# An eight-core decoder layer: order of the work between the attention values and the gates, and two of its inverse square roots

**Profiler page.** The page is one execution under the profiler, slowest core; times in us unless marked ns, Lnnn a source line. Parts: engine busy times, 40 slices in busy tenths (PEclk is TensorE's granted clock), DMA queues, the critical chain, the costliest instruction groups (busy, mean ns, idle before and its releaser), DMA issues.

```text
span 51.2 us, 1116 instructions; the slowest of 8 cores (49.1 to 51.2 us)
## 1 busy us (share of the span) xinstructions
PE 42.5 (83%) x402; PEld 31.6 (62%) x402; DVE 27.7 (54%) x126; ACT 16.1 (31%) x36; POOL 20.9 (41%) x37
## 2 busy tenths in 40 slices
PE   4999944999999598898996999979999999995000
PEld 2334731985875566674563498847999999882000
DVE  0001580974897889916388498206462699703230
ACT  4703120171019565969029131722000290000000
POOL 3971065039999794049408707700024000000500
PEclk9999999999999999999999999999999999999975
DMA  0381399218979899995100000000000000000002
GB/s 0 55 324 49 64 269 359 76 21 216 347 186 331 282 301 301 320 397 250 51 0 0 0 0 0 0 0 0 13 0 0 0 0 0 0 0 0 0 4 98
DMA packets 1876, 5.52 MB, mean 108 GB/s; under 512 B 208, under 2 KB 720, under 8 KB 1488
## 3 DMA queue, kind: packets, MB, share of 16 engines
q1 hardware_dynamic: 1872, 5.46, 34.6%
HBM read 5.33 MB, written 0.13 MB: 107 GB/s over the span
## 4 chain that ended last, share of the span: by engine, by line
PE 63%; DMA 16%; DVE 6%; ACT 5%; issue 3%; POOLq 1%; POOL 0%
PE t_bank L382 38%; PE s_bank L382 21%; DMA context<-context_in 8%; DMA queries<-queries_in 7%; ACT prob L322 5%; PE s_bank L555 2%; DVE masked L714 2%; POOLq L46 1%; DVE x L856 1%; DVE stats L853 1%; DVE q_m L723 1%; PE s_bank L534 1%; PE t_bank L534 1%; ACT o_tr L344 1%; DVE maxima L714 1%
## 5 line engine op out<-in xcount | busy, mean ns | idle before, releaser
L714 DVE CUSTOM_DVE_ANT_0 masked<-s_bank,context 128x128 bf16<-128x128 f32 (+1 forms) x32 | 9.5, 354 | 2.2 <-DMA context<-context_in 1.3
L322 ACT ACTIVATE prob<-t_bank 128x768 f32<-128x768 f32 x8 | 6.2, 810 | 4.5 <-PE t_bank L382 4.5
L382 PE MATMUL s_bank<-k_m,q_m 32*128 32x128 f32 (+1 forms) x64 | 5.5, 344 | 1.6 <-DVE k_m L703 0.7
L223 POOL TENSOR_SCALAR q_m<-q_raw,keys 128x128 f32<-128x128 f32 x6 | 4.7, 785 | 4.4 <-ACT q_raw L290 4.4
L233 POOL TENSOR_TENSOR rms<-ss,half_power 128x4 f32<-128x4 f32 x4 | 4.1, 1018 | 4.1 <-DVE ss L749 4.1
L382 PE MATMUL t_bank<-q_m,k_m 32*128 32x256 f32 (+1 forms) x64 | 5.4, 347 | 0.2 <-ACT prob L322 0.2
L382 PEld LDWEIGHTS s_bank<-k_m,q_m 32*128 32x128 f32 x64 | 3.2, 185 | 3.2 <-issue 1.1
L627 PE MATMUL s_bank<-const-bfloat16-1.0 128*128 128x512 bf16 x10 | 4.4, 625 | 0.8 <-PEq L927 0.8
L382 PEld LDWEIGHTS t_bank<-q_m,k_m 32*128 32x128 f32 x64 | 4.2, 184 | 0.7 <-DVE q_m L723 0.4
L382 PE MATMUL s_bank<-prob,v_sb 128*32 128x256 f32 (+1 forms) x64 | 3.8, 333 | 0.7 <-ACT prob L322 0.4
L279 POOL TENSOR_TENSOR var<-mv,eps 128x1 f32<-128x1 f32 x1 | 0.2, 189 | 8.6 <-DVE mv L854 8.6
(11 more groups left out here) (115 smaller groups left out, 84.2 us busy)
## 6 DMA issues: line engine op xcount, KB each, us to landing
wg_sb<-wgT SPq DMA_DIRECT2D x1, 1024.0 KB, 8.4
wu_sb<-wuT SPq DMA_DIRECT2D x1, 1024.0 KB, 12.7
wd_sb<-wdT SPq DMA_DIRECT2D x1, 1024.0 KB, 14.6
queries<-queries_in SPq DMA_DIRECT2D x1, 384.0 KB, 3.7
context<-context_in SPq DMA_DIRECT2D x1, 320.0 KB, 4.3
second<-second_in SPq DMA_DIRECT2D x1, 256.0 KB, 4.6
values<-values_in SPq DMA_DIRECT2D x1, 256.0 KB, 4.8
wo_by_out<-woN SPq DMA_DIRECT2D x1, 256.0 KB, 4.0
```

Source lines behind the costliest of these rows:

```text
L223: nc.gpsimd.tensor_scalar(q_m[:, half, j, :, m], q_raw[:, half].rearrange("p (a t) -> p a t", a=TB), low, high, ALU.max, ALU.min).then_inc ...
L322: nc.scalar.activation(prob[:, quad, heads], t_bank[:, heads, 0:SEEN], ACT.Exp, scale=SCALING).then_inc(exp_done, 1)
L382: return nc.tensor.matmul(out_ap, lhsT, rhs, start=start, stop=stop, skip_group_check=True)
L714: ins = nc.vector.tensor_tensor_reduce(masked[:, r, cols], s_bank[:, r, cols], mask, 1.0, LOWEST, ALU.add, ALU.max, maxima[:, quad, late, ...
```

**Starting point.**

| | before |
|---|---|
| median of 3 runs | 52.75 us (52.49 to 52.83) |
| the profiled execution: its own time | 52.99 us |
| its span, slowest core | 51.2 us |
| spans of the eight cores | 49.1 to 51.2 us |
| TensorE matmuls busy | 42.5 us (83%) |
| VectorE busy | 27.7 us (54%) |
| ScalarE busy | 16.1 us (31%) |
| GpSimd busy | 20.9 us (41%) |
| chain that ended last | PE 63%, DMA 16%, DVE 6%, ACT 5%, issue 3% |
| mean granted TensorE clock, slowest core | 0.982 |

**Task.**

```python
# differential attention, 16 heads, causal; q, k in 32 half heads of 8 channels
attn = softmax(q * 8 ** -0.5 @ k.T + causal)
attn = attn[:, :, 0] - lam * attn[:, :, 1]
out = attn @ v                                          # 16 channels a head
out = out * rsqrt(mean(out * out, -1) + 1e-05) * g * (1.0 - LAMBDA_INIT)
x = layernorm(x + out @ Wo.T)
# tokens mixed by an attention that the context alone makes (one layer, no heads)
a = softmax((ctx @ Wq.T + bq) @ (ctx @ Wk.T + bk).T)
x = layernorm(x + x @ a.T)                              # a.T acts on the channel axis of x
# feed-forward, 1024 hidden channels
x = layernorm(x + (silu(x @ w_gate.T) * (x @ w_up.T)) @ w_down.T)
```

**Change tried.** The first half of the mixed weights (`weights_mixed(0)`) is computed ahead of the last quad's `times_v`, which is no longer split around `pv_transposed(2)`; `heads_transposed(1)` comes ahead of `output_projection(0)`. VectorE copies quad 2's values where ScalarE did. GpSimd squares quads 0 to 2 instead of VectorE; VectorE squares quad 3, sums quads 2 and 3 at once, ScalarE takes their roots, VectorE inverts them and scales both quads at once. The last layer norm's power becomes a ScalarE root with a bias and a VectorE reciprocal. Three one-element activations stand where ScalarE goes over to another function. The down weights' load waits for the first scaled heads. The first four gate blocks take the first half of the channels for all four, then the second half, and `tokens_mixed` follows all four instead of two. The warm-up has 8 matmuls, not 10.

```diff
-WARM_UP = 10
+WARM_UP = 8
...
             load(wu_sb[:], wuT, "wu")
+            sp.wait_ge(o_ready, 1)
             load(wd_sb[:], wdT, "wd")
...
+            def squares(quad):
+                by_head = o_q[:, quad].rearrange("p (h c) -> p h c", c=DV)
+                pool.wait_ge(combined[quad], 3)
+                nc.gpsimd.tensor_tensor(o_sq[:, quad, :, 0:DV], by_head, by_head, ALU.mult).then_inc(combined[quad], 1)
...
             pool.wait_ge(power_made, 1)
-            for quad in range(QUADS):
-                inverse_norms(quad)
+            squares(0)
+            squares(1)
+            inverse_norms(0)
+            inverse_norms(1)
+            squares(2)
             pool.wait_ge(var_ready, 1)
             nc.gpsimd.tensor_tensor(rstd_1[:], var_1[:], half_power[:, 0:1], ALU.pow).then_inc(rstd_1_ready, 1)
-            link(nc.gpsimd.tensor_scalar(eps_1[:], var_1[:], EPS, 0.0, ALU.mult, ALU.add))
-            pool.wait_ge(var_2_ready, 1)
-            link(nc.gpsimd.tensor_tensor(var_2[:], mv[:, 2, 1:2], eps_1[:], ALU.add))
-            nc.gpsimd.tensor_tensor(rstd_2[:], var_2[:], half_power[:, 0:1], ALU.pow).then_inc(rstd_2_ready, 1)
+            nc.gpsimd.tensor_scalar(eps_1[:], var_1[:], EPS, 0.0, ALU.mult, ALU.add).then_inc(eps_1_ready, 1)
...
-            pv_copy(2)
             pv_copy(3)
+            nc.scalar.activation(first_exp[:], nc.const_aps.tensor(0.0, [P, 1], F32), ACT.Sqrt)
             mixed_copy(0)
             heads_out(0)
+            act.wait_ge(last_ss, 1)
+            nc.scalar.activation(roots[:], ss[:, 2:4], ACT.Sqrt).then_inc(last_roots, 1)
             mixed_copy(1)
             heads_out(1)
             act.wait_ge(uT_ready, 1)
             nc.scalar.activation(u_tr[:, 0], uT_banks[0][:, 0:OWN], ACT.Copy).then_inc(uT0_out, 1)
+            nc.scalar.activation(first_exp[:], nc.const_aps.tensor(0.0, [P, 1], F32), ACT.Tanh)
             act.wait_ge(row_scale_ready, 1)
             nc.scalar.activation(row_scale[:], scale_bank[:, 0:OWN], ACT.Copy).then_inc(row_scale_out, 1)
             for half in range(2):
                 act.wait_ge(scale_done, half + 1)
                 nc.scalar.activation(th[:, 4 * half:4 * half + 4], scaled[:, 4 * half:4 * half + 4], ACT.Tanh).then_inc(tanh_done, 1)
+            nc.scalar.activation(first_exp[:], nc.const_aps.tensor(0.0, [P, 1], F32), ACT.Sqrt)
+            act.wait_ge(eps_1_ready, 1)
+            act.wait_ge(var_2_ready, 1)
+            nc.scalar.activation(root_2[:], mv[:, 2, 1:2], ACT.Sqrt, bias=eps_1[:]).then_inc(root_2_ready, 1)
...
             def residual_transposed(m):
-                pe.wait_ge(exp_done, 2 * QUADS)
                 pe.wait_ge(x_own_out, 1)
                 pe.wait_ge(mix_ready, TB)
-                if m == 1:
+                if m == 0:
+                    pe.wait_ge(exp_done, 2 * QUADS)
+                else:
                     pe.wait_ge(combined[0], 2)
...
             def heads_transposed(e):
-                pe.wait_ge(o_ready, 2 * e + 2)
+                pe.wait_ge(o_ready, 2 + e)
...
+            def hidden_part(w, bank, f, e):
+                return add(bank[:, blk(f % 4)], w[:, e, blk(f)], u_tr[:, e], start=(f % 4 == 0 and e == 0), stop=(e == EB - 1))
...
             pv_transposed(1)
             times_v(2)
-            times_v(3, [0])
+            weights_mixed(0)
+            times_v(3)
             pv_transposed(2)
-            times_v(3, [1])
             residual_transposed(0)
             pv_transposed(3)
             residual_transposed(1)
-            weights_mixed(0)
             heads_transposed(0)
             weights_mixed(1)
             heads_mixed(0)
+            heads_transposed(1)
             output_projection(0)
-            heads_transposed(1)
             heads_mixed(1)
             output_projection(1)
+            pe.wait_ge(loaded["wg"], 16)
             pe.wait_ge(uT0_out, 1)
+            for f in range(4):
+                hidden_part(wg_sb, gate_banks[0], f, 0)
             pe.wait_ge(uT1_out, 1)
-            pe.wait_ge(loaded["wg"], 16)
-            hidden(wg_sb, gate_banks[0], range(2))
+            for f in range(4):
+                mm = hidden_part(wg_sb, gate_banks[0], f, 1)
+            mm.then_inc(gate_ready, 1)
             tokens_mixed()
-            hidden(wg_sb, gate_banks[0], range(2, 4)).then_inc(gate_ready, 1)
             hidden(wg_sb, gate_banks[1], range(4, 8)).then_inc(gate_ready, 1)
...
-            def normalise(quad):
-                dve.wait_ge(rms_ready, quad + 1)
-                nc.vector.tensor_tensor(o_tok[:, 4 * DV * quad:4 * DV * quad + 4 * DV].rearrange("p (h c) -> p h c", c=DV),
-                                        o_q[:, quad].rearrange("p (h c) -> p h c", c=DV),
-                                        rms[:, quad].unsqueeze(2).to_broadcast([P, 4, DV]), ALU.mult).then_inc(o_ready, 1)
+            def last_sums():
+
+                for quad in (2, 3):
+                    dve.wait_ge(combined[quad], 4)
+                nc.vector.tensor_reduce(ss[:, 2:4], o_sq[:, 2:4], AX.X, ALU.add).then_inc(last_ss, 1)
+
+            def last_inverses():
+                dve.wait_ge(last_roots, 1)
+                nc.vector.reciprocal(rms[:, 2:4], roots[:]).then_inc(rms_ready, 1)
+
+            def normalise(first, quads):
+                dve.wait_ge(rms_ready, first + 1)
+                own = slice(4 * DV * first, 4 * DV * (first + quads))
+                nc.vector.tensor_tensor(o_tok[:, own].rearrange("p (h c) -> p h c", c=DV),
+                                        o_q[:, first:first + quads].rearrange("p q (h c) -> p (q h) c", c=DV),
+                                        rms[:, first:first + quads].rearrange("p q h -> p (q h)").unsqueeze(2)
+                                        .to_broadcast([P, 4 * quads, DV]), ALU.mult).then_inc(o_ready, 1)
...
             values_copy(1)
-            for quad in range(QUADS):
-                for n in range(COMBINE_STEPS):
+            for quad in range(2):
+                for n in range(3):
                     combine(quad, n)
-                if quad > 0:
-                    normalise(quad - 1)
-            normalise(QUADS - 1)
+            combine(0, 4)
+            values_copy(2)
+            combine(1, 4)
+            normalise(0, 1)
+            for n in range(3):
+                combine(2, n)
+            normalise(1, 1)
+            for n in range(4):
+                combine(3, n)
+            last_sums()
+            last_inverses()
+            normalise(2, 2)
...
             nc.vector.bn_aggr(mv[:, 2], stats[:, 2]).then_inc(var_2_ready, 1)
+            dve.wait_ge(root_2_ready, 1)
+            nc.vector.reciprocal(rstd_2[:], root_2[:]).then_inc(rstd_2_ready, 1)
             dve.wait_ge(rstd_2_ready, 1)
             nc.vector.tensor_scalar(x3[:], u_bank[:, 0:E], mv[:, 2, 0:1], rstd_2[:], ALU.subtract, ALU.mult).then_inc(x3_done, 1)
```

More of the change, by code:

```diff
@@ L102, in decoder_layer @@
         rms = sb("rms", [P, QUADS, 4])
+        roots = sb("roots", [P, 2, 4])
+        root_2 = sb("root_2", [P, 1])
         o_tok = sb("o_tok", [P, E])
@@ L124, in decoder_layer @@
         rstd_1 = sb("rstd_1", [P, 1])
-        var_2 = sb("var_2", [P, 1])
         rstd_2 = sb("rstd_2", [P, 1])
@@ L162, in decoder_layer @@
         var_2_ready, rstd_2_ready, x3_done = sem("var_2_ready"), sem("rstd_2_ready"), sem("x3_done")
+        last_ss, last_roots, eps_1_ready, root_2_ready = (sem(n) for n in "last_ss last_roots eps_1_ready root_2_ready".split())
         dve_step, pool_step = sem("dve_step"), sem("pool_step")
@@ L535, in maxima_transposed, with times_v @@
                 mm.then_inc(mT_ready, 1)
-            def times_v(quad, blocks=range(TB)):
+            def times_v(quad):
                 pe.wait_ge(exp_done, 2 * quad + 2)
@@ L542, in times_v @@
                 pe.wait_ge(v_out, 1)
[L543 to L549, removed]
+                for r in range(4):
+                    add(s_bank[tile(r), quad, 0:2 * P], v_sb[:, 0, 4 * quad + r], prob[:, quad, r, 0:2 * P], start=True)
+                for r in range(4):
+                    mm = add(s_bank[tile(r), quad, P:2 * P], v_sb[:, 1, 4 * quad + r], prob[:, quad, r, 2 * P:SEEN], stop=True)
+                mm.then_inc(pv_ready, 1)
             def pv_transposed(quad):
@@ L612, in hidden @@
                     for e in range(EB):
-                        mm = add(bank[:, blk(f % 4)], w[:, e, blk(f)], u_tr[:, e], start=(f % 4 == 0 and e == 0), stop=(e == EB - 1))
+                        mm = hidden_part(w, bank, f, e)
                 return mm
```

**Effect.** The kernel now needs 1.1% less time.

Over 20 runs of each kernel the median went from 52.73 us to 52.08 us. The ratio is 0.9887 with a 95% interval of 0.9859 to 0.9915, so the kernel is 1.1% (0.6 us) faster. The forecast was 53.0 us, within 52.4 to 53.5. All ratios leave out executions in a slower state that the chip falls into now and then, and so this one is not exactly that of the medians (0.9877).

The account below looks back on a forecast made before the run. TensorE was taken to bound the kernel from the values to the end of the down projection, so only its queue or the tail counts: +0.15 +0.55 -0.45 = +0.25 to +0.3 us, 53.0 us, range 52.4 to 53.5.

Parts of the forecast that it names:

- The warm-up ends into a wait for the context's load: Start of the kernel: the two warm-up matmuls end into a wait for the context's DMA, so dropping them gains nothing.
- The down weights were loaded long before use: Down weights' load: loaded long before use, so holding it gains nothing.
- Values to heads: From the last values to the scaled heads: reordering, the double-width sum and ScalarE root end 0.15 us later, net.
- The hole: TensorE ahead of the last values: a 0.43 us hole filled with a 1.03 us mixed-weights block, 0.87 net.
- the road from the last combination to the end of the scaling: VectorE at the heads: should take 2.35 us instead of 2.72, of which 0.99 was waiting for GpSimd's power.
- the start of VectorE's last combination: VectorE ahead of the heads' scaling: starts near 31.15 us instead of 30.63.
- The transposition of quad 2: TensorE, values to heads: starts about 0.8 us later, behind the first mixed weights.
- beginning on the first half of the channels: Gates: gains nothing, as the transposed activations come out just as the output projection ends.
- Gates: Token mixing behind eight more matmuls, about 0.9 us: diagonal ready near 39.87, not 38.97; TensorE stalls 0.55 us.
- Tail: Closing norm: a short root and reciprocal need about 0.55 us against GpSimd's 1.01 us wait, gaining 0.45.
- The other case: Last heads 0.5 us earlier than the VectorE sum: near 52.2 us; faster by over 1% was given 0.17.

**Why the prediction was wrong.**

The main cause of the gain is the pair that the prediction gave nothing: the two warm-up matmuls and the held load. Put alone into the kernel before, the two give a ratio of 0.9895 (0.9837 to 0.9953); the whole change gives 0.9887. The warm-up alone gives 0.9937 (0.9901 to 0.9974), the held load alone 0.9970 (0.9939 to 1.0000), and all the rest of the change alone 1.0001 (0.9965 to 1.0036).

The forecast, 53.0 us with a range of 52.4 to 53.5, lies 0.9 us above the measured 52.08. Some 0.55 us of that are this pair, which was given nothing. The rest, some 0.3 us, are the terms for the heads, the gates and the tail: together they were to cost 0.25 us, and they gave 0.05 back in the traces and cost nothing that the times show.

**The warm-up ends into a wait for the context's load, so nothing from it.** This step failed, and of the pair it is the larger miss, 0.33 us. It was read from the slowest core's trace alone, where it is true. In cores 0, 2, 4 and 7 of the kernel before, the first maxima, at 8.9 to 9.1 us, waited for scores of TensorE, which ran late because the queries' projection stood behind the tenth warm-up matmul until 4.56 us (its first load). In these cores TensorE was also at its lower level, 1.2 GHz, until the record of the full granted clock, 2.4 GHz, begins at 6.2 to 6.7 us, while in core 1 it begins at 5.0 us: the four instructions of the queries' projection take 417 ns each in core 0 and 280 ns in core 1. Since the time is that of the latest core, four cores held up by TensorE's own queue count as much as the one held up by a load. The Trainium skill's "TensorE: Matmul & The Clock Gate" (Part 1) names 1.2 GHz as the idle level and says that the moment of the rise varies from run to run. The trace agrees, and the spread is wider than the half microsecond either way that the Trainium skill gives: 3.4 to 6.7 us between the cores of one kernel. Kernels with 8 warm-up matmuls showed 3.5 to 6.7.

**The down weights were loaded long before use, so nothing from holding them.** This step failed too, though at the metric its 0.16 us are at the edge of the noise. Their own use was indeed far off. But while they streamed in, a packet of 16 KB of instructions came in by DMA near 21 us, by inference TensorE's. Among the weights it ended less than 0.6 us ahead of the first products with the values in four of eight cores, and those took 1.79 to 2.07 us instead of 1.44. The delay goes with the packet's lead in 64 profiled cores: 19 of 32 cores had it with the load early, 1 of 32 with the load held; that the weights' packets make the instruction packet late is inferred from this, as no run changed the fetch alone. The Trainium skill's "Runtime: NRT & Kernel Launch" (Instruction fetch mechanics) says that an engine's stream is refilled by DMA in blocks of 16 KiB and that crossing one is mostly hidden; the traces agree with the size, and with hidden only where the packet led by some 0.8 us.

**Values to heads: 0.15 us later.** Missed by half a microsecond: to the first gate load it was 0.38 us sooner. The hole was filled as said, and the road from the last combination to the end of the scaling took 2.31 us against a forecast of 2.35. What was mis-sized is the start of VectorE's last combination: 0.26 us later relative to the seventh exponential, not 0.52. The transposition of quad 2 came 0.77 us later, near the forecast of 0.8, but VectorE, rid of that quad's squares and sum, went from its combination to the last one in 0.90 us (29.14 to 30.04) where it had taken 1.42 (29.21 to 30.63 before). How the forecast came to 0.52 it does not say. This is the row of the kernel before that begins the 1.42 us:

```profile
29.21 0.21 DVE L739 RECIPROCAL weight<-s_bank 128x8 f32<-128x8 f32 x1 [0.72 <-PE s_bank L555]
```

The heads were scaled 0.15 us sooner. The heads' transposition, which no longer stands behind the first output projection, brought some 0.04 us more, and the gates 0.19: TensorE's loads waited 0.37 us ahead of them before and 0.17 after, so beginning on the first half of the channels was worth something, against the forecast of nothing.

**Gates: a stall of 0.55 us, as the token mixing stands behind eight more matmuls.** The mechanism held and the size nearly did (the forecast's own times, 39.87 less 39.27, give 0.60). TensorE's loads wait 0.63 us for the diagonal matrix of the token scales, and the stretch from gates to scales is 0.71 us longer in every core. Moving the token mixing ahead of four of the gates' instructions brought 0.45 us back in the trace, and the ratio went to 0.9814.

**Tail: 0.45 us gained by a root and a reciprocal in place of GpSimd's sum and power.** It was 0.38 us in the median core.

Heads, gates and tail together were forecast at +0.25 us and measured at -0.05 in the traces, and as no difference in time.

**The other case: 52.2 us if the last heads come out 0.5 us earlier than forecast.** They were scaled 0.30 us earlier than forecast, and by the first gate load it was 0.53. By the forecast's own sum 0.5 us would give 52.5 and not 52.2, and the part of the change that moved the heads measured 1.0001 by itself. That the time came out close to 52.2 is luck; it came from the warm-up and the held load.

**What to carry to other kernels.**

On several cores the time is the latest core's, and which wait makes a core late differs between cores: look at the same wait in all of them before calling a piece of work free. Warm-up work in an engine's own queue delays the first real work wherever its data land sooner. A long program's instructions come in by DMA beside the bulk loads, and here a load that was needed late did better when it was issued late. Where one matmul group feeds statistics whose answer the engine will wait for, it goes ahead of all work that only fills the time.

**What the runs showed of the hardware.**

- Where a packet of instructions ended 0.23 to 0.56 us ahead of a group of 32 matmuls, the group took 0.35 us longer in 12 of 13 cores; where it ended less than 0.2 us ahead, 0.63 us longer in 3 of 3. The profile shows the hole only as "issue", half way through the group; the packet as its cause is inferred.
- Going over to another function cost ScalarE a table load of 1.28 us each time (at 29.19, 33.92 and 41.62 us). The first held up a copy whose input was there at about 27.9 us until 30.60, and TensorE waited 0.29 us for the copy behind that one; it cost nothing, as the last heads were not ready before 32.35. The other two fell where ScalarE had nothing else to do. The root of 128x8 values itself took 0.21 us.
- A reciprocal and a root on two engines (0.48 us with both hand-overs) took half the time of one GpSimd power of 128x4 values (1.01 us).
